# Two layers of sparse graph attention on one core: VectorE's layer-0 loop written out as straight code

### What does this kernel compute?

```python
def _L0_gnn_ref(qs, ks, HpGraph_e_k):
    scores = jnp.einsum('nd,md->nm', qs, ks)
    scores = jax.nn.leaky_relu(scores, negative_slope=LEAKY_SLOPE)
    scores = jnp.where(HpGraph_e_k > 0, scores, NEG_BIG)
    attn = jax.nn.softmax(scores, axis=1)
    return jnp.einsum('nm,md->nd', attn, ks)
...
# --- layer 0 (adj_resnorm) ---
x = _layernorm(x + _L0_gnn_ref(x, L0_gnn_ks, adj), axis=-1)
# --- layer 1 (adj_resnorm): four heads, h @ W, additive scores, softmax over neighbours, elu ---
x = _layernorm(x + _L1_gnn_ref(x, adj, L1_gnn_W, L1_gnn_a), axis=-1)
```

### What was edited?

VectorE's loop over tiles 4 to 61 (29 iterations of two tiles) becomes 58 tiles of straight code. Tile numbers, which the loop held in registers, become constants in VectorE's addresses and semaphore waits. The loops of the other engines, and all loops of layer 1, stay.

```diff
             step(3, 1, 1)
-            with dve.Fori(0, (TILES - 6) // 2) as q:
-                for b in range(2):
-                    step(q * 2 + (4 + b), q + 2, b)
+            for t in range(4, TILES - 2):
+                step(t, t // 2, t % 2)
             step(TILES - 2, TILES // 2 - 1, 0)
```

### What does the profiler show before the change?

How to read it: one execution, slowest core, us unless ns; L and a number is a source line. 1 busy time by engine, 2 the same in 40 slices (tenths; PEclk the granted TensorE clock), 3 DMA queues, 4 the chain that set the end, 5 groups by cost and what they waited for, 6 DMA issues and landing times.

```text
span 3050.4 us, 38610 instructions
## 1 busy us (share of the span) xinstructions
PE 1638.3 (54%) x9026; PEld 1384.7 (45%) x9026; DVE 1760.4 (58%) x9832; ACT 1067.2 (35%) x2433; POOL 2196.5 (72%) x2313
## 2 busy tenths in 40 slices
PE   3766676676666666766634444444444444444443
PEld 1545555464555554545523443433434334334343
DVE  3877777787787777877724434344344344443443
ACT  3666655665666666656420001000010010000100
POOL 2777777777777777777747777777777777777774
PEclk8787887887877877887756666666666666666666
DMA  8666666666666666666312222222222222222222
GB/s 321 245 251 219 234 240 239 220 228 254 231 218 242 247 225 220 239 251 222 83 33 56 58 57 58 57 56 58 57 56 58 57 57 56 57 58 57 57 56 40
DMA packets 113111, 436.31 MB, mean 143 GB/s; under 512 B 41008, under 2 KB 57648, under 8 KB 96560
## 3 DMA queue, kind: packets, MB, share of 16 engines
q1 hardware_dynamic: 39216, 281.36, 23.7%
q0 software_dynamic: 73728, 153.50, 21.4%
HBM read 426.18 MB, written 8.52 MB: 143 GB/s over the span
## 4 chain that ended last, share of the span: by engine, by line
POOL 31%; DVE 28%; issue 22%; PE 13%; DMA 3%; ACT 1%; DVEq 1%; POOLq 0%; SPq 0%; ACTq 0%
POOL keys L525 29%; DVE prod L881 5%; PE ps_y L1215 4%; DVE cand L748 3%; DVE found L758 2%; PE ps_code L1143 2%; DVE cols L756 2%; DVE cand L758 2%; DVE codes L756 2%; DMA keys<-wh_rows,idx 2%; PE ps_score L1169 2%; POOL keys L497 2%; PE ps_spill L1183 2%; DVE prod L894 1%; DMA adj_sb<-in_adj_dram 1%
## 5 line engine op out<-in xcount | busy, mean ns | idle before, releaser
L525 POOL DMA_INDIRECT keys<-wh_rows,idx x1152 | 1096.7, 952 | 385.1 <-issue 344.4
L497 POOL DMA_INDIRECT keys<-in_L_gnn_ks_dram,idx x960 | 916.3, 954 | 377.6 <-issue 273.9
L1215 PE MATMUL ps_y<-keys,ident 128*128 128x128 f32 x1920 | 370.9, 381 | 343.1 <-DVE keys L1076 343.1
L1215 PEld LDWEIGHTS ps_y<-keys,ident 128*128 128x128 f32 x1920 | 358.8, 292 | 358.8 <-DVE keys L1076 186.5
L543 ACT ACTIVATE hit<-adj_sb 128x8192 bf16<-128x8192 int32 x64 | 449.2, 7020 | 44.9 <-DMA adj_sb<-in_adj_dram 44.9
L1034 DVE TENSOR_TENSOR spread<-slot_hot,keys 128x100 f32<-128x100 f32 x192 | 39.5, 261 | 620.6 <-DMA keys<-wh_rows,idx 620.6
L1169 PE MATMUL ps_score<-spread,to_row 128*128 128x25 f32 (+1 forms) x768 | 150.2, 345 | 382.3 <-DVE spread L1034 343.7
L1215 PE MATMUL ps_y<-weighed,ident 128*128 128x128 f32 x1920 | 321.7, 346 | 8.0 <-ACT weighed L601 8.0
L1215 PEld LDWEIGHTS ps_y<-weighed,ident 128*128 128x128 f32 x1920 | 321.3, 265 | 9.4 <-ACT weighed L601 9.3
L1169 PEld LDWEIGHTS ps_score<-spread,to_row 128*128 128x128 f32 x768 | 128.5, 248 | 428.2 <-DVE spread L1034 359.0
L596 ACT ACTIVATE weighed<-keys,prob 128x128 f32<-128x128 f32 x960 | 293.1, 391 | 3.5
(11 more groups left out here) (140 smaller groups left out, 3039.3 us busy)
## 6 DMA issues: line engine op xcount, KB each, us to landing
adj_sb<-in_adj_dram SPq DMA_DIRECT2D x128, 2048.0 KB
keys<-in_L_gnn_ks_dram,idx POOLq DMA_INDIRECT x1152, 2.6
keys<-wh_rows,idx POOLq DMA_INDIRECT x1152
wh_rows<-wh_sb SPq DMA_DIRECT2D x64, 66.0 KB
out_dram<-x SPq DMA_DIRECT2D x64, 64.0 KB, 1.7
weighed<-in_L_gnn_a_dram SPq DMA_DIRECT2D x1, 128.0 KB, 4.4
w_ext<-in_L_gnn_W_dram SPq DMA_DIRECT2D x1, 64.0 KB, 1.8
x_sb<-in_x_dram SPq DMA_DIRECT2D x1, 0.5 KB, 21.4
```

The costliest lines, as they stand in the source:

```text
L497: pool.indirect_dma_start(out=keys[:, b, s, 0:D], out_offset=None, in_=ks, in_offset=bass.IndirectOffsetOnAxis(ap=idx[:, b, s:s + 1], axis ...
L525: pool.indirect_dma_start(out=keys[:, b, s, :], out_offset=None, in_=wh_dram, in_offset=bass.IndirectOffsetOnAxis(ap=idx[:, b, s:s + 1], a ...
L1215: mm(ps_y[:, 0:D], ident[:, :], rows[:, s, 0:D], start=(s == 0), stop=False)
```

### What were the times without the change?

| | |
|---|---|
| median of 3 runs (lowest, highest) | 3056.19 us (3055.61, 3057.75) |
| profiled execution, its span | 3052.23 us, 3050.4 us |
| VectorE busy | 1760.4 us, 58% of the span |
| GpSimd busy | 2196.5 us, 72% |
| TensorE busy, granted clock | 1638.3 us, 54%, 0.721 |
| ScalarE busy | 1067.2 us, 35% |
| chain that ended last | POOL 31%, DVE 28%, issue 22%, PE 13% |

### Did it help?

The straight code takes 3013.51 us (median of four runs, 3011.52 to 3014.78) against 3056.97 us for the loop (median of four). The profiled execution took 3011.52 us, its span is 3009.3 us; the span before was 3050.4 us, so the two traces differ by 41.1 us.

What follows compares the result with a forecast made beforehand. Layer 0 was taken as bound by VectorE's chain, with GpSimd's gathers almost full and the only bound afterwards. GpSimd's wait of 1.36 to 1.44 us times 28 gives 38 to 40 us: 3056 - 38 = 3018 us, between 3010 and 3034.

Steps and rivals of the forecast that it cites:

- The stop is the price of the jump and goes with it: VectorE's layer 0 loop: 6.27 us of issue at each of 28 back-edges, about 182 us, vanishes when written out straight.
- Most of the stop is not on the path: Layer 0: the change is worth only GpSimd's wait for VectorE's indices, 1.36 to 1.44 us per iteration, 38 to 40 us.
- GpSimd becomes the only bound, at 45.27 us for two tiles: Layer 0: without its wait for indices GpSimd takes 45.27 us per two tiles; VectorE without its stop needs 40.4 us.
- VectorE then waits about 5 us in two tiles: Layer 0, straight code: VectorE waits about 5 us per pair of tiles for gathers instead of stopping.
- Layer 1 keeps its time: Layer 1 has the same code as before and should keep its time.
- The strongest way to the other side: Layer 0: VectorE stops 6.3 us for instructions in each of 58 tiles, about 3236 us; chance of slower by over 0.2%: 0.04.
- The reasoning by averages: Layer 0: compared two-tile times, VectorE's 40.4 us with GpSimd's 45.27, and priced the wait at 1.36 us by the stretch's mean.

### Why was the prediction right?

The main cause of the measured 43.5 us: at each of the 28 back-edges of its loop (the jumps from the end of the body to its start) VectorE stood still for 6.5 us, which made it slower than GpSimd's gathers by 1.4 us in two tiles. The straight code has no back-edge, the gathers become the only bound of layer 0, and GpSimd's wait for L823, the line in which VectorE writes a tile's indices, fell from 91.2 us to 45.3, of which 42.0 are the wait before the very first gather. Straight code that takes its tile numbers from a register again, and so has no stop but the old address arithmetic, took 3010.9 us; that shows that the missing stop is enough. Straight code with 27 extra maxima (8.15 us) for every two tiles took 3058.9 us, and between 200 and 1400 us GpSimd waited 47.6 us for L823, where it had waited 41.5 before the change; with 21 (6.34 us) it took 3013.0. That shows the floor.

The two halves of the change are not two gains that add up. With constants VectorE had room for 6.34 us of extra work in two tiles without any loss, nearly the length of the stop, so constants alone, with the stop left in place, might have brought most of the gain too. No run had constants and the stop together.

The steps, one by one:

- **The stop is the price of the jump and goes with it.** It went: 181.1 us of issue before L792, the first instruction of the loop's body, became 0.2. Only the reading "of the jump" was too wide. A two-turn loop over one memset in the same place took 0.43 us a turn and 3009.0 us in all, so a short jump does not stop the engine. A body of four tiles has 13 stops of 5.8 us, one for each back-edge, so it doesn't grow with the body either. The instruction queue moved 158 packets before, 78 with straight code and 114 with the body of four tiles: 80 packets more than the straight code for 28 back-edges and 36 more for 13, 2.9 and 2.8 for each (8.2 KB a packet, 1.29 MB / 158). The straight code with 21 and 27 more maxima for every two tiles moved only 83 and 84 packets. The further packets and the stop go together; that the engine waits for just them is inferred. The Trainium skill has it so in "Runtime: NRT & Kernel Launch", section "Instruction fetch mechanics": a taken branch whose target is outside the two pages held on chip has to fetch that page by DMA before it goes on. The traces agree so far as they show it, with the stop for the long jump and none for the short one; where the jump's target lay among these pages they do not show.
- **Most of the stop is not on the path.** Right: of 182 us of stops 43.5 us were gained. 38 us were forecast from GpSimd's waits, and the idle time of its gathers behind the first one fell by 40.9 - 1.1 - 1.7 = 38.1 us. This is the term that carried the sum.
- **What the sum left out.** The gathers of layer 0 were 3.9 us shorter in all (1094.6 instead of 1098.5 us), the first came 1.1 us earlier, and from the last one on it took 2.0 us longer: together 3 us more than forecast in the traces. The medians differ by 2.4 us more than the profiled spans do.
- **GpSimd becomes the only bound, at 45.27 us for two tiles.** It takes 45.1 us, with only the usual 0.3 us between gathers.
- **VectorE then waits about 5 us in two tiles.** It waits 2 x 2.95 = 5.9 us for gathered rows. Here the prediction had taken VectorE's need, 40.4 us, as the same in both forms. With constants it is less: outside its waits and stops VectorE needed 18.7 us a tile in the loop and 18.2 in the straight code, 1.0 us in two tiles. This changed nothing in the time, as VectorE was off the path by then.
- **Layer 1 keeps its time.** From its first gather on it took 3050.4 - 1576.4 = 1474.0 us before and 3009.3 - 1533.5 = 1475.8 after.
- **The strongest way to the other side**, a stop in every tile for instructions that are used only once, did not come: VectorE's waits in the straight code have no issue of over 0.4 us in layer 0.

The reasoning by averages would have failed for a milder change. With four tiles in the loop's body VectorE needs less than the gathers on the mean, and yet the kernel took 3024.7 us, 11 us over the straight code. Each stop of 5.8 us comes at once: the tile with it took VectorE 26.1 us against the 22.6 of the gathers, 3.5 us more, where its usable lead was 2.6 us, and so GpSimd waited again (8.4 us more for L823 in the trace). In the same trace the gathers are 6 us longer in all; the cause of that wasn't found.

### What carries over to other kernels?

Look in the profile for "issue" before the first instruction of a loop's body, once an iteration: in this kernel it was the cost of a long jump back, 6.5 us. But price it by what the bounding engine waits for in the same stretch, here 1.4 us, and not by its own length; beyond the point at which the other engine becomes the floor nothing more is to be had. A body of twice the length halved the number of stops, but a stop that uses up more than the lead over the next engine still shows.

### What did the runs show of the hardware that was not expected?

The stop shows only in one loop. The loops of GpSimd and ScalarE over the same tiles, and VectorE's own loop of layer 1, show nothing of the kind once an iteration: GpSimd has 0.3 us between gathers across its back-edges in the straight code, the largest issue of ScalarE there, in the trace before the change, is 3.0 us and comes three times, and VectorE has none in its loop of layer 1. For two tiles these leave about 36, 60 and 56 instructions in the trace, against 249 for VectorE in layer 0. Where between them the limit lies was not tried. Of TensorE the traces do not tell: its body starts with a wait for VectorE (335.4 us in 51 times between 200 and 1400 us, before L1176), under which a stop could lie unseen.

Kernels that differ only in VectorE's code, with GpSimd never waiting for it, took 3007.97 to 3013.51 us: two of them with extra work (10 maxima, 3008.0; a short loop, 3009.0) took less time than the plain straight code, though the intervals of their ratios overlap with its own. The sum of the 2304 gathers goes with it in the profiled executions: 912.9 + 181.7 + 1098.2 = 2192.8 us in the straight code and 2193.5 us with 21 maxima (3013.0), but 2188.3 us with 10 maxima and 2188.9 us with the short loops. So 4 to 5 us, or 0.15%, of such a comparison between these kernels is the gathers' own length, and a difference of that size says nothing about the change; why the length differs stays open.
